# ScalarE copies the tap weights after half a token block instead of after two

## What was changed

The two copies of `keep_taps` move within ScalarE's queue: from behind the evacuations of all four halves of blocks 0 and 1 to behind those of one half, the second half of block 0, which is computed first. No instruction is added or taken away, and the other engines' queues are the same.

```diff
             for k in range(FULL):
                 for h in HALF_ORDER:
                     last_and_first_tap(k, h)
-            keep_taps()
+                    if (k, h) == (0, 1):
+                        keep_taps()
             act.wait_ge(S["consts"], 8)
```

## The program it belongs to

```python
xp = x @ in_proj_w.T + in_proj_b                    # x: 32 x 256 tokens, 128 features; 512 outputs
x1, x2 = jnp.split(xp, 2, axis=-1)
u = conv(transpose(x1), conv_w, padding=[(3, 0)])   # 4 taps along the sequence, channel by channel
u = silu(transpose(u + conv_b))
h = dA * h + dB * u_t                               # scan over the sequence, 16 states a channel
y = einsum(h, C_param)
x = layernorm(x + (y * silu(x2)) @ out_proj_w.T + out_proj_b)
...                                                 # then layernorm, a shared expert and one of eight
x = layernorm(x + shared_out + routed_out)
```

## The kernel as it stood

| what | value |
|---|---|
| median of three runs | 405.06 us (405.04 to 405.56) |
| the profiled execution, its time | 407.82 us |
| its span, first to last instruction | 405.2 us |
| TensorE matmuls, busy | 357.6 us (88%) |
| VectorE, busy | 303.4 us (75%) |
| ScalarE, busy | 236.2 us (58%) |
| GpSimd, busy | 196.0 us (48%) |
| TensorE's part of the chain that ended last | 70% |
| mean granted TensorE clock | 0.955 |

### Profiler output for the unedited kernel

One profiled execution on the slowest core, in us unless ns is written; L12 is line 12 of the kernel. 1 busy time (PEld: TensorE's weight loads), 2 busy tenths in 40 slices (PEclk: granted clock), 3 DMA queues, 4 the chain that ended last, 5 costly groups with the idle time before them and its releaser, 6 DMA issues.

```text
span 405.2 us, 8348 instructions
## 1 busy us (share of the span) xinstructions
PE 357.6 (88%) x2684; PEld 266.0 (66%) x2684; DVE 303.4 (75%) x1050; ACT 236.2 (58%) x465; POOL 196.0 (48%) x216
## 2 busy tenths in 40 slices
PE   8699999999999899998885957899999999999900
PEld 3244444434454477786564757899999999999900
DVE  6999956657788798889585844977777877888850
ACT  4996555555545469798465435345665665567520
POOL 2332322322110011154887887777777745546771
PEclk9699999999999999999998896999999999999975
DMA  6135582087440021112221241234233223221110
GB/s 157 50 53 107 111 155 44 0 252 208 161 162 2 1 81 52 53 53 67 70 77 40 61 100 54 74 84 99 68 93 106 81 68 78 69 61 40 53 52 19
DMA packets 46970, 32.58 MB, mean 80 GB/s; under 512 B 26720, under 2 KB 39776, under 8 KB 46928
## 3 DMA queue, kind: packets, MB, share of 16 engines
q1 hardware_dynamic: 41168, 18.01, 18.9%
q0 software_dynamic: 5184, 13.78, 9.5%
q10 hardware_dynamic: 576, 0.27, 0.5%
HBM read 16.16 MB, written 13.77 MB: 74 GB/s over the span
## 4 chain that ended last, share of the span: by engine, by line
PE 70%; POOL 10%; DVE 10%; issue 3%; ACT 3%; DMA 1%; SPq 0%; POOLq 0%; ACTq 0%; DVEq 0%
PE bank L392 12%; PE bank L557 8%; PE bank L568 7%; PE bank L571 7%; PE bank L554 7%; POOL sorted_rows L1375 7%; PE bank L415 5%; PE bank L433 5%; PE bank L476 4%; PE bank L444 4%; PE bank L496 3%; PE bank L398 3%; POOL kk L1354 2%; PE bank L494 2%; PE bank L527 2%
## 5 line engine op out<-in xcount | busy, mean ns | idle before, releaser
L1392 POOL DMA_INDIRECT out<-u_reg,e_reg x71 | 69.0, 972 | 36.4 <-ACT u_reg L766 23.9
L758 ACT ACTIVATE u_reg<-bank 128x512 f32<-128x512 f32 x71 | 42.5, 598 | 60.8 <-PE bank L557 58.2
L1375 POOL DMA_INDIRECT sorted_rows<-t_reg,slot x64 | 66.5, 1038 | 19.8 <-issue 17.8
L392 PE MATMUL bank<-work,late 128*128 128x512 f32 (+3 forms) x112 | 52.7, 615 | 3.8 <-ACT late L617 3.8
L1319 POOL TENSOR_TENSOR work<-work 128x512 f32<-128x512 f32 x18 | 23.0, 1277 | 55.6 <-DVE work L846 55.5
L557 PE MATMUL bank<-u_reg 128*128 128x128 f32 x284 | 44.9, 281 | 2.1 <-DVE u_reg L1179 2.1
L1354 POOL TENSOR_TENSOR kk<-var_a,half_neg 128x4 f32<-128x4 f32 x16 | 16.5, 1031 | 59.8 <-DVE var_a L1145 59.6
L554 PE MATMUL bank<-u_reg 128*128 128x128 f32 x284 | 43.8, 277 | 1.5 <-ACT t_reg L704 1.5
L568 PE MATMUL bank<-u_reg 128*128 128x128 f32 x284 | 43.7, 277 | 0.0
L392 PEld LDWEIGHTS bank<-work,late 128*128 128x128 f32 x112 | 22.1, 199 | 32.4 <-issue 27.8
L571 PE MATMUL bank<-u_reg 128*128 128x128 f32 x284 | 43.3, 275 | 0.0
(11 more groups left out here) (211 smaller groups left out, 718.2 us busy)
## 6 DMA issues: line engine op xcount, KB each, us to landing
work<-xT SPq DMA_DIRECT2D x32, 256.0 KB, 2.8
sorted_rows<-o_reg POOLq DMA_DIRECT2D x6, 786.0 KB, 5.1
e_reg<-sorted_rows SPq DMA_DIRECT2D x71, 65.5 KB, 2.0
out<-u_reg,e_reg POOLq DMA_INDIRECT x71, 2.2
t_reg<-t_reg SPq DMA_DIRECT2D x8, 128.0 KB, 3.4
work<-ew SPq DMA_DIRECT2D x8, 128.0 KB, 3.9
t_reg<-ew SPq DMA_DIRECT2D x1, 1024.0 KB, 10.3
sorted_rows<-t_reg,slot POOLq DMA_INDIRECT x64, 2.4
```

The source lines that it names most:

```text
L392: mm(tap_columns(at, tap), w_taps[:, tap * P:(tap + 1) * P], seen_columns(xT_sb[k % XR], tap), start=(tap == 3), stop=False)
L758: af(hs[j % 4], bank[2 + j % 3][:, :], ACT.Silu).then_inc(S["d_act"], 1)
L1375: g.indirect_dma_start(sorted_rows, bass.IndirectOffsetOnAxis(ap=slot[:, t:t + 1], axis=0), z_rows[:, t, :], None).then_inc(S[f"scat{b}"], 16)
L1392: g.indirect_dma_start(out, bass.IndirectOffsetOnAxis(ap=zs[j % ZN][:, DM:DM + 1].bitcast(I32), axis=0), yt[j % YR], None).then_inc(S[f"d_ ...
```

## Timing with the edit

The kernel now needs 1.1% less time.

The kernel after took 401.39 us (median of four, 401.25 to 401.68), beside 405.31 us for the kernel before timed with it: a ratio of 0.9893, 95% interval 0.9859 to 0.9926. Its profiled execution took 401.37 us with a span of 399.4 us and a mean granted clock of 0.964. In the two traces the span falls by 405.2 - 399.4 = 5.8 us, 1.9 us more than the medians do.

What follows compares the result with a forecast made beforehand. The prediction took TensorE's idle before the tap matmuls, waiting for ScalarE's late copies, and the slow clock after it as the bound. 3.41 + 2.65 = 6.06 us, taken as 5.9 off 405.06, gave 399.2 us, range 398.3 to 401.9.

Steps and rivals of the forecast that it cites:

- a loss further back: Stages behind the first: they start about 6 us earlier, and little of the summed 6.06 us is taken off, leaving 5.9 us.
- the case that the clock still falls: TensorE's tap matmuls still run at the lower clock; only 3.41 us of gain remain, giving 401.65 us.
- The start: TensorE's first tap matmuls: ScalarE's copies come 3.41 us earlier, so the idle ahead shrinks from 3.76 to 0.35 us.
- The clock: TensorE's eight tap matmuls behind the idle: the clock stays up, so 3.58 us instead of 6.23, 2.65 us more gained.
- the other engines catch up: First stage: VectorE, GpSimd and ScalarE work off TensorE's lead of some 6 us before the stage ends.
- The rival: TensorE, running ahead, meets a full bank or late input; idle and slow stretch return, VectorE delayed 0.87: 406.3 us; slower 0.03.

## Review

### Why the prediction was right, and 2.2 us too hopeful

The prediction said 399.2 us (range 398.3 to 401.9), faster by 5.9 us; the kernel took 401.39 us, faster by 3.9 us than the kernel before timed beside it (405.31 us, where the forecast had been taken off 405.06). The way it went and the mechanism were right. The sizes were not: both terms were taken from one execution that paid more than most, and a loss further back was put at almost nothing. That the time still fell into the range is partly luck. The range reached up far enough to take in the case that the clock still falls, which was put at 401.65 us; the clock did not fall, and the kernel came close to that time for other reasons.

**The main cause.** ScalarE copied the tap weights some 3 us after they were ready, and TensorE, for which ScalarE waited ten times in this stage, stood idle for them and then ran at 1.2 GHz. With the copies behind the first half block, TensorE has no idle ahead of the tap matmuls; they start at 11.92 us and take 3.68 us at a granted clock of 1.00. In a second trace of the kernel before they started at 14.90 and took 5.38 us: 2.98 us of start and 1.70 us of clock. That sum, 4.68 us, is exactly what the next stage gained (its first matmuls at 76.39 instead of 81.07). With the late copies left as they were but three dummy matmuls in the gap, the clock stayed at 1.00 and that stage began at 79.67 us: 1.40 us of the 4.68 came with the clock alone, 3.28 us with the copies moved. Medians divide the gain alike. The kernel with the gap filled took 404.15 us, 1.1 us under before (the interval of the ratio, 0.9953 to 1.0002, just reaches no change), and the kernel with the copies moved another 2.8 us less. So about seven tenths of the gain is the start, three tenths the clock.

**The start, forecast at 3.41 us, was worth about 3.** The forecast shifted the copies by three evacuation pairs, an evacuation pair being ScalarE's last and first tap of one half. The trace it was read from had its parameters land late: ScalarE's first instruction ran at 6.20 us, in five other traces between 5.29 and 5.58. So ScalarE ran late against TensorE and TensorE's idle was 3.76 us; in the second trace it was 2.71, and more than the idle there is can't be taken away. And the copies can't use the whole shift: they now wait 0.27 us for TensorE's last transpose. With the copies placed one pair later still, the tap matmuls came only 0.87 us later, not the 1.14 us of a pair.

**The clock, forecast at 2.65 us, was the term most oversized.** The forecast let the tap matmuls go from 6.23 us to the next block's 3.58. The granted clock fell behind the idle in both traces of before, but the tap matmuls took 6.23 us in one and 5.38 in the other, and by the medians of the kernel with the gap filled the whole effect is 1.1 us, at most 1.9. The Trainium skill, "TensorE: Matmul & The Clock Gate", section "What's actually happening", says of the start of a kernel that the point at which the clock changes differs from run to run, because what sets it isn't started anew with the kernel. No run here shows that cause; what the rows show, in the middle of a kernel, is 0.85 us between two executions of one kernel, whose idles differed too.

**The warning was on the page.** The profiled execution of before took 407.82 us, 2.8 us more than the median of 405.06. A sum read from its rows is a saving against 407.8, not against 405.1. Its span was 405.2 - 402.9 = 2.3 us longer than that of the second trace, and 82.85 - 81.07 = 1.78 us of that lay in the first stage.

**That the other engines catch up was right.** ScalarE waited for TensorE four times instead of ten, VectorE's first taps were not delayed, and TensorE waited for no bank: all of the lead reached the next stage.

**Behind that stage the forecast took off 0.16 us, and more was lost.** The rival, that TensorE's lead comes back as a new idle, did not happen in the first stage. But of the lead of 4.68 us over the second trace of before, 3.5 us of span were left in one execution of the kernel after; in another it was 4.4 at the next stage and 4.5 in the span. The difference arose in one later stage, from TensorE's start behind an idle near 240 us: the same work took 9.36 us in the one, 8.12 us in the other, 8.85 and 8.42 us in the two of the kernel before. So the loss is no fixed price of the change, and other executions of either kernel have more or less of it. But seven of the kernel's eight timed spans lie between 399.2 and 399.6 us and one at 398.4, so the smaller lead is likely the usual one; whether the order of the copies has a part in that stays open.

### What to carry to other kernels

In a queue that runs in order, as ScalarE's did here, put the work that another engine waits for right behind the point at which its data is ready; evacuations that nobody yet waits for can come after. Before a sum is made from a trace, compare the profiled execution's own time with the median: what it lies above may be in the very idle and clock stretches that one wants to remove, as 1.78 of 2.3 us were here. An idle of TensorE can cost more than its length: behind 2.71 and 3.76 us of it a stretch at 1.2 GHz followed here, behind 0.73 us none. That second part wants a range, not a number.

### What the runs showed of the hardware

The time of the kernel before spreads much more than its repeated medians tell: its 25 executions timed with the experiments went from 403.34 to 408.08 us, six of them between 403.34 and 403.70, while the kernel with the gap filled stayed within 403.18 to 404.56. That is what one would see if the clock stayed up in some executions of before; no trace of such a one was taken, so this is not shown. A part of the spread has another source, for the gap-filled kernel's times spread by 1.4 us as well.

The clock plays a part in a later stage too, where TensorE starts again near 238 us, behind an idle of 4.77 us in the first and of 3.16 us in the second trace of the kernel after. These are three stretches of 2 us in the one and in the other:

```profile
238.00:240.00 2.00, 1.30 (x4) 1.30 (x5) 0.61 (x2) 1.96 (x3) 1.65 (x2) 0.50 0.20 67
240.00:242.00 2.00, 2.00 (x10) 2.00 (x9) 0.00 (x0) 0.97 (x1) 1.43 (x2) 0.50 0.20 67
242.00:244.00 2.00, 2.00 (x12) 2.00 (x11) 0.00 (x0) 0.60 (x1) 1.44 (x2) 0.50 0.10 34
```

```profile
238.00:240.00 2.00, 1.12 (x3) 1.12 (x4) 0.80 (x2) 1.96 (x4) 1.70 (x2) 0.61 0.21 67
240.00:242.00 2.00, 2.00 (x10) 2.00 (x10) 0.00 (x0) 1.15 (x1) 1.39 (x3) 0.54 0.13 44
242.00:244.00 2.00, 2.00 (x20) 2.00 (x20) 0.62 (x2) 0.60 (x1) 1.61 (x2) 1.00 0.17 57
```

In the last of them one execution of the same kernel still ran at 0.50 and got through 12 matmuls, the other was back at 1.00 and got through 20. The two spans, 399.4 and 398.4 us, differ the same way. Neither the idle nor the clock ahead of it was alike in the two: in the second, TensorE had run at 0.50 from 232 to 234 us already, in the first at 1.00. Why the clock came back later in the first is not shown.
